# Token tiles of a transformer layer loaded through two queues, SyncE's and ScalarE's, instead of one

## The edit

ScalarE issues the second halves: three ahead of everything, the other 13 behind the statistics of the tile after the one that held the buffer. SyncE keeps the first halves. Waits, sizes and semaphores of the loads are as before.

```diff
@@ scalar_program
+        def load_second_half(t):
+            s = x_slot(t)
+            if X_PREV[t] is not None:
+                e.wait_ge(s_na, 3 * X_PREV[t] + 3)
+                e.wait_ge(s_nb, 2 * X_PREV[t] + 2)
+            e.dma_start(XF[s][:, 2048:4096], x_d[t * 128:(t + 1) * 128, 2048:4096]
+                        ).then_inc(s_xb[s], 16)
+
+        for t in range(3):
+            load_second_half(t)
         e.wait_ge(s_set, 1)
         for t in range(17):
             if t < 16:
                 statistics(t)
+            for q in range(3, 16):
+                if X_PREV[q] == t - 1:
+                    load_second_half(q)
             if t > 0:
                 place_tokens(t - 1)
@@ sync_program, load_tokens
             e.dma_start(XF[s][:, 0:2048], x_d[t * 128:(t + 1) * 128, 0:2048]
                         ).then_inc(s_xa[s], 16)
-            if X_PREV[t] is not None:
-                e.wait_ge(s_na, 3 * X_PREV[t] + 3)
-                e.wait_ge(s_nb, 2 * X_PREV[t] + 2)
-            e.dma_start(XF[s][:, 2048:4096], x_d[t * 128:(t + 1) * 128, 2048:4096]
-                        ).then_inc(s_xb[s], 16)
```

## The program it belongs to

```python
x = x + attn(layernorm(x), Wq, Wk, Wv, Wo)      # 32 query heads, 8 KV heads of 128, causal, rotary
x = x + lora_moe(layernorm(x), A, B, Wr)        # 4 experts of rank 16, the best 2 gated by softmax
def layernorm(x, eps=1e-5):                     # over the last axis
    return (x - mean(x)) / sqrt(var(x) + eps)
```

## Where the time went without the edit

| | before |
|---|---|
| time, median of 3 runs (lowest to highest) | 3236.97 us (3005.52 to 3340.2) |
| profiled execution | 2997.89 us |
| its span, slowest of 8 cores | 2996.3 us (2982.6 to 2996.3) |
| granted TensorE clock, mean of each core | 0.982 to 0.988 |
| TensorE busy | 2856.0 us, 95% |
| VectorE, ScalarE, GpSimd busy | 1563.3, 1266.3, 222.1 us |
| SyncE's DMA queue, share of 16 engines | 28.8% |

### One profiled run, no edit

The page is one execution under the profiler, slowest core; times in us unless marked ns, Lnnn a source line. Parts: engine busy times, 40 slices in busy tenths (PEclk is TensorE's granted clock), DMA queues, the critical chain, the costliest instruction groups (busy, mean ns, idle before and its releaser), DMA issues.

```text
span 2996.3 us, 54781 instructions; the slowest of 8 cores (2982.6 to 2996.3 us)
## 1 busy us (share of the span) xinstructions
PE 2856.0 (95%) x13952; PEld 1324.4 (44%) x13952; DVE 1563.3 (52%) x3138; ACT 1266.3 (42%) x2133; POOL 222.1 (7%) x278
## 2 busy tenths in 40 slices
PE   4899999999999999999999999999999999999996
PEld 2444444444444444444444444444444444444442
DVE  6746666666656656656656666643323213313313
ACT  4735555555555555555555555533311111111110
POOL 4610000000000000000000000000000000000000
PEclk7999999999999999999999999999999999999996
DMA  9633334433434434433321222354659968967954
GB/s 269 225 80 78 75 72 78 78 68 72 81 66 80 80 71 80 80 73 72 74 45 38 51 45 49 99 168 162 210 191 245 251 220 210 239 245 193 247 190 125
DMA packets 109741, 380.17 MB, mean 127 GB/s; under 512 B 16400, under 2 KB 53392, under 8 KB 81424
## 3 DMA queue, kind: packets, MB, share of 16 engines
q1 hardware_dynamic: 87664, 253.93, 28.8%
q0 software_dynamic: 19488, 118.55, 19.6%
q10 hardware_dynamic: 2304, 4.20, 0.5%
HBM read 390.28 MB, written 83.89 MB: 158 GB/s over the span
## 4 chain that ended last, share of the span: by engine, by line
PE 87%; DVE 4%; DMA 3%; issue 3%; ACT 2%; DVEq 0%; SPq 0%; POOL 0%; ACTq 0%; POOLq 0%
PE ps L369 40%; PE ps L443 29%; PE ps L398 7%; PE ps L414 7%; DMA XF<-x 2%; PE ps L425 1%; ACT E L615 1%; PE ps L458 1%; DVE AO L788 1%; DMA W<-wos 1%; PE ps L353 1%; PE ps L502 1%; DVE E L759 0%; DVE ACC L780 0%; DMA SWP<-QT 0%
## 5 line engine op out<-in xcount | busy, mean ns | idle before, releaser
L369 PE MATMUL ps<-XT,W 128*128 128x512 bf16 x6144 | 1544.6, 380 | 6.4 <-DVE VV L730 6.3
L615 ACT ACTIVATE E<-ps,CV 128x512 bf16<-128x512 f32 (+3 forms) x1280 | 791.5, 621 | 850.2 <-PE ps L398 526.4
L443 PE MATMUL ps<-AOT,W 128*128 128x512 bf16 x4096 | 931.7, 381 | 6.5 <-DMA W<-wos 5.4
L369 PEld LDWEIGHTS ps<-XT,W 128*128 128x128 bf16 x6144 | 594.2, 98 | 647.0 <-issue 14.8
L780 DVE TENSOR_TENSOR ACC<-ACC,E 128x512 f32<-128x512 f32 (+3 forms) x1024 | 618.4, 604 | 497.7 <-ACT E L615 428.4
L443 PEld LDWEIGHTS ps<-AOT,W 128*128 128x128 bf16 x4096 | 397.3, 98 | 488.3 <-issue 27.2
L398 PE MATMUL ps<-QT,KT 128*128 128x512 bf16 (+3 forms) x1280 | 444.5, 347 | 6.8 <-DVE QT L749 6.6
L414 PE MATMUL ps<-E,VV 128*128 128x512 bf16 (+3 forms) x1280 | 444.4, 347 | 1.9 <-ACT RI L622 1.6
L636 ACT ACTIVATE HB<-HT 128x512 bf16<-128x512 f32 x128 | 80.6, 629 | 674.2 <-DVE HT L795 674.2
L795 DVE TENSOR_TENSOR HT<-ps,HT 128x512 f32<-128x512 f32 x128 | 88.4, 691 | 352.5 <-PE ps L443 352.3
L759 DVE TENSOR_TENSOR E<-E,TRI 128x128 bf16<-128x128 bf16 x512 | 114.1, 223 | 165.6 <-ACT E L615 158.3
(11 more groups left out here) (79 smaller groups left out, 1151.8 us busy)
## 6 DMA issues: line engine op xcount, KB each, us to landing
W<-wos SPq DMA_DIRECT2D x128, 1024.0 KB, 6.7
W<-w POOLq DMA_DIRECT2D x48, 1024.0 KB, 9.4
XF<-x SPq DMA_DIRECT2D x32, 1024.0 KB, 8.7
wos<-wo POOLq DMA_DIRECT2D x64, 512.0 KB, 5.5
HT<-xt POOLq DMA_DIRECT2D x128, 256.0 KB, 7.0
out<-HT SPq DMA_DIRECT2D x112, 256.0 KB, 8.0
SWP<-QT SPq DMA_DIRECT2D x256, 64.0 KB, 2.0
aos<-AO SPq DMA_DIRECT2D x128, 128.0 KB, 1.7
```

What stands on the lines that cost most here:

```text
L369: ins = nc.tensor.matmul(PS[p % 2][:, 0:512], W[wb][:, c * 128:(c + 1) * 128], x_tokens(g, c), start=(c == 0), stop=(c == 31))
L443: ins = nc.tensor.matmul(PS[p % 2][:, 0:512], W[wb][:, c * 128:(c + 1) * 128], AOT[q % 2][:, c * 512:(c + 1) * 512], start=(c == 0), stop= ...
L615: nc.scalar.activation(E[n % 6][:, off:512], PS[SBANK[n]][:, off:512], AF.Exp, bias=CV[:, 2:3], scale=SCL).then_inc(s_exp, 1)
```

## Measured

New time over old: 1.0038, so close to no change.

| | before | after |
|---|---|---|
| median of 13 runs (lowest to highest) | 3003.65 us (2995.38 to 3340.2) | 3015.45 us (3008.2 to 3367.57) |
| ratio to before, 95% interval | 1 | 1.0038 [1.0026, 1.0051] |
| profiled execution | 2997.89 us | 3008.2 us |
| span of the slowest core | 2996.3 us | 3006.7 us |
| granted TensorE clock, mean of each core | 0.982 to 0.988 | 0.982 to 0.989 |

The change costs 0.38%, about 0.0038 x 3003.65 = 11.4 us.

What follows compares the result with a forecast made beforehand. Transfers were taken to bound the stage first, TensorE afterwards; +3 to +8 us from later issues and -5 to -10 us from bandwidth share summed to about 0, so 3003 us, no change, range 2988 to 3245 us.

Steps and rivals of the forecast that it cites:

- the sum: Whole kernel: +3 to +8 us from later issues, -5 to -10 us from bandwidth share, about 0, 10 us either way.
- Transfers bound the stage first, TensorE behind it: Where the change acts: DMA share 1.02 at 40 to 50 us; at 90 to 100 us 0.56, TensorE busy 7.89 us.
- All that moves is the point of issue: Half-tile loads: no byte or buffer wait goes away; ScalarE issues second halves behind the next tile's statistics, most some 3 us later.
- Later issues cost 3 to 8 us: Second halves: most issued some 3 us later, mostly hidden since wanted some 15 us after; +3 to +8 us in the sum.
- Two queues beside the weights' queue gain 5 to 10 us: Loads of x on two queues beside the weights' queue: the 27.01 us transfer may lose 5 to 10 us, an estimate.
- ScalarE stands at its wait for GpSimd, the strongest way to slower: In 13 tiles, late halves run into full transfers: 5 us a tile, 65 us, 3065 us; chance of slower 0.03.
- The rest of the kernel does not change: Behind the stage: TensorE's projections, 1544.6 us on the page, stay as they are.

## Afterwards

### Why the prediction was wrong: a second queue changes the order in which the first halves land

The forecast was 3003 us and no change; measured was 3015.45 us, a ratio of 1.0038 [1.0026, 1.0051], 11.4 us slower. The median lay in the stated range of 2988 to 3245 us, but that is far wider than the sum's 10 us either way, and the sum earns nothing by it. The direction was missed: no change was forecast, and the difference is small but clear of noise.

**The main cause.** The larger part of the loss is made by the first six half tiles, of which three are now issued at once on ScalarE's queue. With only these three on ScalarE and the other 13 back on SyncE the kernel was 1.0026 [1.0012, 1.0039], 7.8 us slower; with these three back on SyncE and the other 13 on ScalarE it was 1.0011 [1.0001, 1.0021], 3.3 us slower. The intervals overlap, and the stage ended 7.0 and 5.6 us late, so how the loss divides is known roughly only.

Before, the halves landed in the order in which VectorE takes them: the first at 7.7 us, the second at 11.4, tile 1 complete at about 18.6. After, tile 0's halves shared the engines and both came at 12 us, and tile 1's first half, behind a 32 KB load in SyncE's queue, was overtaken by its second half (15.5 us) and came at 21.7 us. Tile 1 was aggregated 5.4 us later (26.4 instead of 21.0 us, mean of the cores), buffers came free later, and the transfers, full before from 20 to 30 us (share 0.99, 326 GB/s), sank to 0.65 and 226 GB/s.

Two further runs show that the order does it. With everything on SyncE's queue, the second half of tile 0 issued ahead of its first and the second halves of tiles 1 and 2 ahead of both first halves, tile 1 was aggregated at 26.6 us and the stage ended 5.2 us late; the ratio, 1.0018 [0.9992, 1.0045], does not decide by itself, but the mean span of the cores was 4.6 us above that of before [2.3, 6.8], as with the three halves on ScalarE (4.5 us [2.7, 6.2]). With the change kept and only the 32 KB load taken out of SyncE's queue and given to GpSimd, tile 1 was aggregated at 23.3 us and the mean span was 5.1 us above that of before [3.2, 7.0], against 9.1 to 11.5 us in the change.

The Trainium skill, DMA: Bandwidth & Descriptors, Queues, rings and completion order, says that each DMA engine takes turns, a packet at a time, between the queues that have work for it. The trace agrees: both halves of tile 0 landed at 12 us where one alone took until 7.7, and from 10 to 14 us, with the 32 KB load under way, the two queues moved 153 and 148 packets, but 1.09 and 0.12 MB. The Trainium skill, DMA: Bandwidth & Descriptors, Issuing engines are not separate DMA queues, says that issuing from several engines only saves the time that a sequencer needs to issue. The traces agree that no bandwidth came from it: from 10 to 20 us 316 GB/s were moved before and 320 after.

**Step by step.**

- *Transfers bound the stage first, TensorE behind it.* Right; the transfers' share was 1.01 at 40 to 50 us after, where it had been 1.02.
- *All that moves is the point of issue.* This is the step that failed. The sum had a term for the 13 later halves and one for the shares of bandwidth, and none for the first six halves, whose point of issue hardly moved but whose order of landing did. With the change made to them alone the kernel was 7.8 us slower [3.6, 11.7], of 11.4 us.
- *Later issues cost 3 to 8 us.* With the later issue alone, all on SyncE, the kernel was 1.0006 [0.9989, 1.0023], 1.8 us, and the mean span -0.3 us [-2.2, 1.6]: smaller than thought, or nothing. The delay was assumed at 3 us for most halves; on the slowest core the issues came 1.1 to 10.3 us behind the end of GpSimd's normalisation, which frees the buffer, 2.7 us in the median.
- *Two queues beside the weights' queue gain 5 to 10 us.* This term failed too: no gain was left in the time. With the first three second halves back on SyncE, tile 6, whose second half the gain was forecast for, was aggregated at 70.2 us against 72.1 before; but tile 4 had come at 51.8 instead of 47.7 and tile 7 came at 81.9 instead of 79.4. On one core tile 4's second half was issued 1.4 us later and was 3.1 us longer in flight; that it was slowed by sharing with the next tile's first half is likely but not shown. In all this kernel was 1.0011 [1.0001, 1.0021], 3.3 us slower, where the term said faster. The later issue alone cost next to nothing; what of the 3.3 us is the sharing and what the issues in ScalarE's order was not separated.
- *ScalarE stands at its wait for GpSimd, the strongest way to slower.* Not seen: on the slowest core each issue came within 0.13 us of the start of the statistics' last instruction (the first at 28.33 us behind 28.20) and took 0.33 to 0.34 us. Its price was also added wrongly: 65 us on 3003 are 3068, not 3065.
- *The rest of the kernel does not change.* Right as far as the rows go: ScalarE's last normalisation ended 10.1 us later (mean of the cores) and the kernel 11.4 us.

### What to carry to other kernels

Where a pipeline starts cold and its first tiles are already in order on one queue, a second queue added no bandwidth here; it turned "first one, then the next" into "both late", and the first consumer paid. Ask of each of the first transfers when it lands and who waits for it, and look for a small load in front of a needed one: a queue that stands at it is overtaken by the other, and here moving it won back a third to a half of the loss. With three buffers the late start was not absorbed by the full transfers behind it, because the transfers rested while the buffers waited to be freed.

### What the runs showed of the hardware

- Even shares: with one queue at work the second half tile of 1 MB landed 3.7 us behind the first (7.7 and 11.4 us), and two halves on two queues, issued together at 1.06 us, landed at 11.9 and 12.1 us.
- Shares go by packets and not by bytes. A 32 KB load of 128 rows of 256 B held its queue about as long as a half tile of 1 MB, 128 rows of 8 KB, took the other one. Between two first halves it landed at 15.3 us, 3.4 us behind the half ahead of it; from 10 to 14 us the other queue moved 153 packets and 1.09 MB, its own queue 148 packets and 0.12 MB. On SyncE alone it landed at 11.7 us, 0.3 us behind the half ahead. With this load first in the queue, the other queue's half landed at 8.2 us and SyncE's at 15.7; with it issued by GpSimd both landed at 11.7 to 11.9 us.
- More in flight was not faster for the one that was waited for: beside the weights, tile 4's second half took 19.7 us on ScalarE's queue, where it had taken 16.6 us on SyncE's (one core of one execution each).
